# The last tap of a depthwise convolution computed beside TensorE, with VectorE evicting the sums

### What does this kernel compute?

```python
xIOw = x @ in_proj_w.T                       # 3072 channels used here, D = 1024
xIO, w = xIOw[..., :3072], xIOw[..., 3072:]
y = conv_general_dilated(transpose(xIO), conv_w, strides=(1,), padding=[(3, 0)],
                         feature_group_count=3072)      # y[c,t] = sum_k w[c,k] x[c,t+k-3]
xIO = transpose(y + conv_b)                  # then xs, I, O by 1024 channels, 16 heads
out = ssd(O, w, I, xs, 64)                   # chunked scan with a running state
out = out.reshape(b, S, 1024) @ out_proj_w.T
```

### What does the change do?

For pairs 1 to 7 TensorE computes three of the four taps. ScalarE reads every ip block a second time out of PSUM, scales it by the fourth tap, adds the bias and writes it as f32 into `r3`, a new buffer of three places. VectorE adds it to the three taps in PSUM and writes the bf16 result, which ScalarE did before. The semaphore `r_ev` is split into one for each reader. `r3` lies in the second of the experts' weight buffers, so that chunk 1 of the weights is loaded after the output projection, as chunk 2 is.

```diff
--- before.py
+++ after.py
@@ -360,6 +360,22 @@
 
 
 RING, TBANK = unit_counts()
+
+
+def ring_readers():
+
+
+    count = {"act": 0, "dve": 0}
+    out = {}
+    for unit in RING:
+        who = "dve" if unit[0] == "cv" and unit[1] > 0 else "act"
+        count[who] += 1
+        out[unit] = (who, count[who])
+    return out, count
+
+
+READER, N_READ = ring_readers()
+RING_ORDER = list(RING)
 
 
 
@@ -568,7 +584,8 @@
         wp_mm, dec_pe, dec_dve, dec_act = (sem("wp_mm"), sem("dec_pe"), sem("dec_dve"),
                                            sem("dec_act"))
         zero_set, dg_set = sem("zero_set"), sem("dg_set")
-        r_mm, r_ev, t_mm, t_ev = sem("r_mm"), sem("r_ev"), sem("t_mm"), sem("t_ev")
+        r_mm, t_mm, t_ev = sem("r_mm"), sem("t_mm"), sem("t_ev")
+        r_ea, r_ed = sem("r_ea"), sem("r_ed")
         g_mm, g_mk, g_off = sem("g_mm"), sem("g_mk"), sem("g_off")
         s_mm, s_cp = sem("s_mm"), sem("s_cp")
         y_mm, y_rd, y_tm = sem("y_mm"), sem("y_rd"), sem("y_tm")
@@ -627,13 +644,19 @@
                            AF.Identity).then_inc(l_te[n], 1)
 
 
+        def read_out(unit):
+            who, n = READER[unit]
+            return (r_ea if who == "act" else r_ed), n
+
+        r3 = P.sb_at("r3", [128, 3, 512], F32, CH + 16 * KB)
+
         def pe_unit(pe, unit):
             kind, q, u = unit
             if kind in ("ip", "cv"):
                 r = RING[unit]
                 ps = pR[:, (r % 2) * 512:(r % 2) * 512 + 512]
                 if r >= 2:
-                    pe.wait_ge(r_ev, r - 1)
+                    pe.wait_ge(*read_out(RING_ORDER[r - 2]))
                 j, b = divmod(u, 4)
                 m = q * 3 + j
                 if kind == "ip":
@@ -644,20 +667,22 @@
                                         start=(dt == 0), stop=(dt == ND - 1))
                 else:
                     pe.wait_ge(dg_set, m + 1)
-                    for k in range(4):
+                    pe.wait_ge(*read_out(("ip", q, u)))
+                    taps = 4 if q == 0 else 3
+                    for k in range(taps):
                         ins = pe.matmul(ps, dg[:, m % 2, k, :],
                                         xraw[:, m % 2, b * 512 + k:b * 512 + k + 512],
-                                        start=(k == 0), stop=(k == 3))
+                                        start=(k == 0), stop=(k == taps - 1))
                 ins.then_inc(r_mm, 1)
                 return
             n = TBANK[unit]
             if n >= 1:
                 pe.wait_ge(t_ev, n)
             if kind == "tO":
-                pe.wait_ge(r_ev, RING[("cv", q, 2 * u + 1)] + 1)
+                pe.wait_ge(*read_out(("cv", q, 2 * u + 1)))
                 src, lo = xcO[:, :], u * 1024
             elif kind == "tI":
-                pe.wait_ge(r_ev, RING[("cv", q, 4 + 2 * u + 1)] + 1)
+                pe.wait_ge(*read_out(("cv", q, 4 + 2 * u + 1)))
                 src, lo = xcI[:, q % 2, :], u * 1024
             else:
                 pe.wait_ge(y_tm, q * 4 + 2 * u + 2)
@@ -674,14 +699,25 @@
                 ps = pR[:, (r % 2) * 512:(r % 2) * 512 + 512]
                 j, b = divmod(u, 4)
                 m = q * 3 + j
+                if READER[unit][0] == "dve":
+                    return
                 act.wait_ge(r_mm, r + 1)
                 if kind == "ip":
-                    act.activation(xraw[:, m % 2, 3 + b * 512:3 + b * 512 + 512], ps,
-                                   AF.Identity).then_inc(r_ev, 1)
+                    ins = act.activation(xraw[:, m % 2, 3 + b * 512:3 + b * 512 + 512], ps,
+                                         AF.Identity)
+                    if q > 0:
+
+                        n = (q - 1) * 12 + u
+                        if n >= 3:
+                            act.wait_ge(r_ed, n - 2)
+                        ct = CT[j] + q
+                        ins = act.activation(r3[:, n % 3, :], ps, AF.Identity,
+                                             bias=cb[:, ct:ct + 1], scale=cw[:, ct, 3:4])
+                    ins.then_inc(r_ea, 1)
                 else:
                     dst = (xcO[:, :], xcI[:, q % 2, :], xcX[:, q % 2, :])[j]
                     act.activation(dst[:, b * 512:(b + 1) * 512], ps, AF.Identity,
-                                   bias=cb[:, CT[j] + q:CT[j] + q + 1]).then_inc(r_ev, 1)
+                                   bias=cb[:, CT[j] + q:CT[j] + q + 1]).then_inc(r_ea, 1)
             elif kind == "tI":
                 act.wait_ge(t_mm, TBANK[unit] + 1)
                 act.activation(Itm[:, q % 2, u * 8:(u + 1) * 8, :],
@@ -705,6 +741,15 @@
                                   ident[:, None, :].broadcast_to([128, 4, 128]),
                                   cw[:, ct, :, None].broadcast_to([128, 4, 128]),
                                   ALU.mult).then_inc(dg_set, 1)
+            elif kind == "cv" and q > 0:
+                r = RING[unit]
+                j, b = divmod(u, 4)
+                n = (q - 1) * 12 + u
+                dst = (xcO[:, :], xcI[:, q % 2, :], xcX[:, q % 2, :])[j]
+                dve.wait_ge(r_mm, r + 1)
+                dve.tensor_tensor(dst[:, b * 512:(b + 1) * 512],
+                                  pR[:, (r % 2) * 512:(r % 2) * 512 + 512], r3[:, n % 3, :],
+                                  ALU.add).then_inc(r_ed, 1)
             elif kind == "tO":
                 dve.wait_ge(t_mm, TBANK[unit] + 1)
                 for k, dst in ((0, Oe), (1, Od)):
@@ -719,7 +764,7 @@
 
         def pe_scores(pe, s):
             hp, g = divmod(s, 4)
-            pe.wait_ge(r_ev, RING[("cv", hp, 8 + g)] + 1)
+            pe.wait_ge(*read_out(("cv", hp, 8 + g)))
             if s >= 1:
                 pe.wait_ge(g_off, 2 * s)
             else:
@@ -881,7 +926,8 @@
 
             pe.wait_ge(opw_ld, 16)
             pe.wait_ge(t_ev, N_TB)
-            pe.wait_ge(r_ev, N_RING)
+            pe.wait_ge(r_ea, N_READ["act"])
+            pe.wait_ge(r_ed, N_READ["dve"])
             for tt in range(NT):
                 if tt >= 2:
                     pe.wait_ge(o_res, tt - 1)
@@ -1264,7 +1310,7 @@
                 e, k = divmod(c, 8)
                 if c == 0:
                     pool.wait_ge(dec_dve, DVE_TAB)
-                elif c == 2:
+                elif c in (1, 2):
                     pool.wait_ge(o_mm, NT)
                 elif c >= 3:
                     pool.wait_ge(p_mm, (c - 2) * 8)
```

### What did one profiled run look like?

One profiled execution on the slowest core, in us unless ns is written; L12 is line 12 of the kernel. 1 busy time (PEld: TensorE's weight loads), 2 busy tenths in 40 slices (PEclk: granted clock), 3 DMA queues, 4 the chain that ended last, 5 costly groups with the idle time before them and its releaser, 6 DMA issues.

```text
span 2788.8 us, 37872 instructions; the slowest of 8 cores (2757.5 to 2788.8 us)
## 1 busy us (share of the span) xinstructions
PE 2606.3 (93%) x13414; PEld 1109.5 (40%) x13414; DVE 1597.2 (57%) x2037; ACT 873.1 (31%) x1073; POOL 226.3 (8%) x253
## 2 busy tenths in 40 slices
PE   2899988999999999999999999989899999888999
PEld 1455544444444444444444444443222222224331
DVE  5455556673745547365563745777677777768002
ACT  2455551201000000000000000026677777752660
POOL 0000000000000000000000000021111111113000
PEclk9999998999999999999999999999999999999995
DMA  6111143581845828275481836331222211126002
GB/s 170 16 20 20 20 65 121 92 153 31 153 86 99 143 42 152 49 137 105 80 154 33 153 66 120 54 127 24 57 57 53 57 53 46 27 55 113 1 1 121
DMA packets 55061, 218.12 MB, mean 78 GB/s; under 512 B 15634, under 2 KB 20898, under 8 KB 36706
## 3 DMA queue, kind: packets, MB, share of 16 engines
q0 software_dynamic: 29344, 156.30, 32.8%
q1 hardware_dynamic: 24818, 59.31, 6.4%
q10 hardware_dynamic: 720, 0.09, 0.0%
HBM read 359.12 MB, written 12.85 MB: 133 GB/s over the span
## 4 chain that ended last, share of the span: by engine, by line
PE 79%; DVE 8%; issue 4%; ACT 3%; DVEq 3%; DMA 3%; SPq 0%; ACTq 0%
PE pY L1116 11%; PE pG L1116 11%; PE pR L1116 11%; PE pY L1097 5%; PE pR L1097 5%; PE pG L1097 5%; PE pR L642 4%; PE pS L1336 3%; PE pY L1394 3%; PE pT L1336 3%; PE pY L1396 3%; PE pR L648 2%; ACT eS L1405 2%; PE pR L1377 2%; PE pY L231 2%
## 5 line engine op out<-in xcount | busy, mean ns | idle before, releaser
L1426 DVE TENSOR_TENSOR eS<-eS,toep 128x1024 bf16<-128x1024 bf16 x456 | 353.2, 787 | 140.5 <-ACT eS L1405 139.5
L1116 PE MATMUL pY<-wout,win 128*128 128x512 bf16 x1368 | 324.8, 380 | 2.8 <-DVE xres L1070 2.8
L1116 PE MATMUL pG<-wout,win 128*128 128x512 bf16 x1368 | 324.5, 380 | 0.0
L1116 PE MATMUL pR<-wout,win 128*128 128x512 bf16 x1360 | 321.3, 379 | 0.0
L1405 ACT ACTIVATE eS<-pR 128x1024 bf16<-128x1024 f32 x228 | 234.7, 1029 | 85.8 <-PE pR L1377 85.6
L1405 ACT ACTIVATE eS<-pG 128x1024 bf16<-128x1024 f32 x228 | 234.8, 1030 | 61.2 <-PE pG L1377 60.6
L1394 PE MATMUL pY<-eS,vt 128*65 128x512 bf16 x456 | 177.8, 390 | 46.9 <-DVE stB L1440 37.1
L1219 DVE TENSOR_TENSOR wacc<-pR,wacc 128x1024 f32<-128x1024 f32 x128 | 156.7, 1224 | 90.4 <-PE pR L1116 90.1
L1219 DVE TENSOR_TENSOR wacc<-pG,wacc 128x1024 f32<-128x1024 f32 x128 | 156.7, 1224 | 89.1 <-PE pG L1116 88.8
L1219 DVE TENSOR_TENSOR wacc<-pY,wacc 128x1024 f32<-128x1024 f32 x128 | 156.7, 1224 | 80.7 <-PE pY L1116 80.5
L1116 PEld LDWEIGHTS pY<-wout,win 128*128 128x128 bf16 x1368 | 134.1, 98 | 164.9 <-issue 4.8
(11 more groups left out here) (232 smaller groups left out, 3262.2 us busy)
## 6 DMA issues: line engine op xcount, KB each, us to landing
win<-w_in POOLq DMA_DIRECT2D x64, 1024.0 KB, 10.1
wout<-w_outT POOLq DMA_DIRECT2D x64, 1024.0 KB, 14.5
toep<-toep SPq DMA_DIRECT2D x8, 1984.0 KB, 9.2
xs<-x SPq DMA_DIRECT2D x16, 512.0 KB, 4.7
xres<-x SPq DMA_DIRECT2D x4, 2048.0 KB, 20.6
invb<-inv SPq DMA_DIRECT2D x64, 128.0 KB, 2.9
out<-xres SPq DMA_DIRECT2D x16, 512.0 KB, 2.6
ipw<-ipw POOLq DMA_DIRECT2D x24, 256.0 KB, 3.8
```

The source lines that it names most:

```text
L1116: ins = pe.matmul(acc[n % 3][:, nh * 512:(nh + 1) * 512], win[c % 3][:, a, dt * 128:(dt + 1) * 128], wout[c % 3][:, a, nh * 512:(nh + 1) * ...
L1426: dve.tensor_tensor(es, es, toep[:, p % 2, :, off:off + 512], ALU.mult).then_inc(sc_al, 1)
```

### How fast was the old version?

| | before |
|---|---|
| time, median of 3 (lowest to highest) | 2790.93 us (2790.61 to 2807.47) |
| the profiled execution: its time, and the span of its slowest core (5) | 2790.39 us, 2788.8 us |
| spans of the other cores | 2757.5 to 2787.5 us |
| PE busy | 2606.3 us (93%) |
| DVE busy | 1597.2 us (57%) |
| ACT busy | 873.1 us (31%) |
| mean granted TensorE clock, core 5 | 0.971 |

### Faster or slower?

Change in run time: +1.4%.

The kernel takes 2829.76 us (median of 6 runs), against 2790.77 us for the kernel before in the same comparison: a ratio of 1.0138, 95% interval 1.0118 to 1.0159, some 39 us slower. Some executions of any kernel here are slower, with a lower granted clock on the cores of a die, and ratios leave them out. The forecast was 2814 us, range 2790 to 2833.

What follows compares the result with a forecast made beforehand. TensorE was taken to set the pace in layer 0's scan; some 6 us of stalls against 2.6 saved gave about 3.3 us a pair, 23 us for seven: 2790.9 + 23 = 2814 us, range 2790 to 2833.

Steps and rivals of the forecast that it cites:

- the two likely classes: Whole kernel's time against the kernel before: within 1% had chance 0.58, slower by over 1% 0.38.
- VectorE has the room on average, but not in the order: Scan of layer 0: VectorE goes from 23 to 31 of a pair's 40 us; solid blocks delay sums, stalls about 1 us each.
- the four blocks: VectorE's solid stretches around each fourth scan step: transposed products, masks, state, combination; about 1 us stall after each.
- The sum also stands ahead of the state's mask: In many scan steps VectorE's program order puts the sum before the state's mask; no separate size given.
- A second, smaller wait: Scan: the half an ip block leaves is free after 0.60 + 0.69 us instead of 0.60; a transpose queued behind is as late.
- The shorter convolutions save 2.6 us a pair: Scan, TensorE: 84 matmuls fewer remove 18.1 us in all, 2.6 in each pair, if nothing takes their place.
- The stalls come to some 6 us a pair: Scan: about 1 us after each of four blocks, 0.2 to 0.8 at some six other places, against 2.6 saved.
- Loading weight chunk 1 later costs 0 to 3 us: Experts' weights: the later load costs 0 to 3 us, as it has about 15 us to land.
- The other side, 2774 us: Scan: VectorE's gaps take up the sums without holding TensorE, keeping nearly all of 18.1 us; faster by over 1%: 0.04.

### Why was the prediction right in its direction and short in its size?

The main cause of the loss: four of a pair's twelve convolution blocks finish while VectorE works through a solid block of other work, so their sums are made late, and the next convolution, which needs the same half of the PSUM tile, can't start. The kernel became slower by a ratio of 1.0138 (39 us); the state-space scan of layer 0 ends 33.9 us later. Reckoned from a kernel with three taps and ScalarE reading every block as before (the last tap left out; the scan ends at 426.3 us), the change adds 41.1 us (467.4), and only 7.2 us had been saved by the shorter convolutions. With ScalarE's second reading taken away 26.7 of them stayed (453.0), with 28 waits for a sum on VectorE, four in every pair, 27.2 us. With four of the twelve sums of a pair given back to ScalarE, 24.3 of these 26.7 us were gone (428.8), although VectorE kept the other eight. What the four cost while ScalarE also makes its second reading was not measured alone.

The measured 2830 us lie inside the range, near its upper end. Of the two likely classes the less likely one came, slower by over 1% (0.38), and not within 1% (0.58): the loss was forecast at 23 us and is 39.

- *VectorE has the room on average, but not in the order; this costs about 1 us after each of the four blocks.* Right, in place and size: four waits a pair, 27.2 us in 28 of them, 0.97 each, measured without the second reading. VectorE was busy for 25.57 us of 40.
- *The sum also stands ahead of the state's mask.* Nothing of this shows in TensorE's listed waits: those for the masked state come to 0.5 us, against 3.8 before.
- *A second, smaller wait: the half of the PSUM tile is free after two readings instead of one, and a transpose behind them is later.* Right, and also in size: beside the 4 us after the blocks the forecast left about 2 of a pair's 6 us of stalls to it. From a projection's end to the next use of its half it is 1.78 us instead of 1.11, four times a pair (27 waits in seven pairs); the last convolution of each pair waits too (4.4 us in all), and a transpose in six of them (4.6 us). Without the second reading the scan ends 14.4 us earlier, 2.1 us a pair. With the second reading taken from SBUF, so that the half is free after the first, it ends 8.2 us earlier. The reading takes 0.77 us, not the 0.69 taken from the eviction in the profile before.
- *The shorter convolutions save 2.6 us a pair.* This is the step that failed. Three taps alone, with ScalarE evicting as before, let the scan end only 7.2 us earlier, 1.0 us a pair; the whole kernel stood at a ratio of 0.9986 (0.9965 to 1.0008). The saving was taken from TensorE's busy share, 39.09 of 40 us, as if nothing else were close. But a listed matmul lasts 0.38 us and gives way after 0.216, so the busy share covers waits up to the difference. Under it lay chains of other engines that were just met: a projection followed 1.11 us after the end of the one before, which is ScalarE's eviction, where four taps and a scan step take 1.09. With three taps it was 1.11 again. Making the eviction short gave 2.4 us of the missing 10.9, and the waits for VectorE's masked state grew from 4.0 to 5.9 us; so VectorE's chain stands right behind. The gaps between the starts of TensorE's matmuls (with 0.215 us for one of 512 columns) give an estimate of where the missing 1.6 us a pair went: with three taps alone they are longer by 0.7 us a pair ahead of convolutions, by 0.6 ahead of projections (three that wait for ScalarE's eviction), by 0.2 ahead of a transpose and by 0.2 ahead of the products that wait for VectorE's combination. A part of the first is a cost that the prediction doesn't name: with a semaphore for each reader a convolution has three wait instructions instead of two, and the one that waits for its diagonals is listed with a wait of 0.33 us instead of 0.22. What this third instruction costs over all convolutions wasn't measured alone.
- *The stalls come to some 6 us a pair.* With a pair at 45.1 to 45.7 us instead of 40.61, and 1.0 us really saved, it is 5.9 (41.1 us in seven pairs). The stalls were right; what was taken off them, 2.6, should have been 1.0. That leaves 4.9 us a pair, 34 us in seven: the scan's measured loss.
- *Loading weight chunk 1 later costs 0 to 3 us.* The experts took 1275.8 us instead of 1274.4. That is within the bounds, and no wait of TensorE on the load was seen.
- *The other side, 2774 us: VectorE's gaps take up the sums.* They do for eight of twelve. Even then the time would not have been 2774: with those eight on VectorE, four on ScalarE and no second reading, the ratio was 0.9978 (0.9946 to 1.001).

The remaining 5 us between the scan's 33.9 and the kernel's 39 lie within the interval (33 to 44 us); 2 of them appear up to the experts' end.

The Trainium skill, Perfetto Trace Analysis, "Identifying the Most-Contended Engine", says that for TensorE the matmul busy share is no good measure of how near one is to the limit. The trace agrees: 39.09 of 40 us busy, and of 2.6 us a pair taken out 1.0 came back.

The reading of the waits was itself a trap. After the change the profile gives 19 waits of a convolution, 19.0 us, to ScalarE's second reading. Twelve of them, 14.6 us, were waits for VectorE's sum; in the one looked at closely the sum and the reading ended within 0.04 us of each other, and the convolution's first wait instruction, the one for the half that VectorE reads, was passed right after the sum. Seven, 4.4 us, were ScalarE's. With the second reading gone altogether 28 waits for a sum remained. In "Identifying Dependency Chains" the same page of the Trainium skill says that an instruction that waits on several engines may have extra semaphore instructions ahead of it. The trace agrees: every convolution has three of them, 51 ns each, one more than before. In the trace they start 0.1 us apart, not 51 ns, behind the condition that comes last. A convolution started 0.37 us after the sum that freed it (286.23 to 286.60), a projection 0.25 us after ScalarE (266.72 to 266.97).

### What carries over to other kernels?

An engine in program order is free for a hand-over only if it is free at that moment: before giving it evictions that another engine waits on, mark where its solid blocks lie and which hand-overs fall into them, and leave those with the old reader; here four of twelve made 24.3 of 26.7 us. Work taken from an engine that looks full is worth its own time only where no other chain ties with it; take the work out alone once and measure, before building what is to replace it. Where a wait has several conditions, check by the program which one it can be before believing the name in the row, and look at when the wait instructions ahead of it were passed: the first that is late names the condition.

### What did the runs show of the hardware?

Each wait condition ahead of a convolution or a projection is an instruction of its own in the queue of TensorE's sequencer, listed with 51 ns. Behind a condition that blocks, the others are still to be passed, 0.1 us each: 286.3, 286.4 and 286.5 us, and the matmul at 286.60. A third one made a blocked convolution 0.11 us later (0.33 us against 0.22). A ScalarE reading of 128x512 f32 from PSUM took 0.60 us to bf16 without scale or bias, 0.69 us with a bias to bf16, and 0.77 us with scale and bias to f32.
